# Attention chunk pipeline: state sums taken two chunks late and key additions held back

## The chip, the cores and the metric

One Trainium2 chip, one program on its 8 cores (two dies of four). Each core works on its own: there is no communication between cores. The metric is the device time in microseconds of the slowest core. Per core there are TensorE (matmuls, from here on PE), VectorE (DVE), ScalarE (ACT), GpSimd (POOL) and SyncE (SP), which only issues DMAs here. Each takes its instructions in the order in which they are written, and semaphores tie them together.

## The reference, cut to what matters

```
x = x + attention(layernorm(x))     # x: 2 x 2048 x 512, 16 query heads, 4 key/value heads of 128
x = x + ffn(layernorm(x))           # 512 -> 2048 -> 512, 4-bit weights with scales, low-rank terms

# attention is linear attention with decay: per head, over chunks of tokens,
q, k = rope(x @ wq), rope(x @ wk);  v = x @ wv
state = decay(chunk) * state + (k * decay)^T @ v      # a 128x128 state per head
o     = mask * (q @ k^T) @ v + (q * decay) @ state
```

## The kernel before, in words

Every core owns 512 tokens (4 chunks of 128, numbers 12 to 15), and goes through the 12 chunks that precede them only for their contribution to the state. All products that matter are of 32-bit values, each split into a high part (fp32r) and a low part (the rest), and `split_product` (lines 192 to 196) multiplies low by high, high by low, and high by high: three matmuls for one.

The first stage is a loop over the 16 chunks. It ends near 150 us of the span; queries, scores, the output projection and the feed-forward layers come after it and are hardly touched. For chunk n, the stage does this:

- DVE takes the layer norm's statistics (`statistics`), makes scale and offset (`norm_scale`; POOL does it for groups 3, 4 and 5, chunks 4 to 9), ACT takes the square root (`root`) and applies them (`normalize`).
- PE transposes the chunk (`transpose_x`, called T(n) below, line 619). ACT casts the high part out of the bank (`high_of_transposed`), DVE subtracts for the low part (`low_of_transposed`).
- PE multiplies by the key weights (`keys`, K(n)) and the value weights (`values`, V(n)): 12 matmuls each, 384 columns wide up to chunk 7, 512 from chunk 8 on.
- DVE multiplies the keys by cosine and sine (`rotate_keys`, lines 974 to 976), POOL adds the two halves (`add_keys`, line 1462), ACT casts (`high_keys`), DVE subtracts (`low_keys`, line 984).
- ACT copies the values (`copy_values`), POOL multiplies them by each head's decay in two halves u = 0 and 1 (`decay_values`, line 1480; u = 0 is two operations 512 wide, u = 1 is 128 wide at chunk 0 and grows to two of 512 from chunk 10 on), ACT casts (`high_decayed`, line 1266), DVE subtracts (`low_decayed`, line 989). There is one buffer for each u, so `decay_values(n, u)` waits for the state sums of n - 1.
- PE adds the chunk to the states (`state_sums`, S(n)), again in the halves u = 0 and u = 1.

The order on each engine is written out by hand. On PE before the change it is K(n), T(n+1), V(n), S(n-1); from chunk 12 on a transpose of keys (Tk(n)) stands between the halves of S(n-1). On DVE a step is: rotate n, low_decayed of n-1 (both halves), low of the transposed n+1, low_keys n, then statistics or norm_scale. On ACT: high_decayed of n-1, high of the transposed n+1, copy_values n, high_keys n, normalize n+2, and in steps 7 to 10 a cast of a query weight. On POOL: add_keys n, decay_values n, perhaps norm_scale, and in steps 7 to 10 the low part of that query weight (`low_weight`, line 1443), which needs ACT's cast. Before the loop stands a prologue that splits the eight key and value weights while they arrive, and warms the PE clock up with matmuls on ones (line 827).

In the feed-forward part `whole_weight` builds a weight from its 4-bit integers (`stage`), its scales and the low-rank product. For the first `POOL_TILES` weights ACT subtracts 7.5 (`center_stage`) and POOL multiplies by the scales (`scale_weight`); for the others DVE does both in one operation (line 1067).

Of the kernel before, what the change touches and what calls it, by code (L numbers as in the profile page):

```python
# [40 lines left out]
KT = D // P  # L41
# [81 lines left out]
POOL_TILES = 4  # L123
FIRST_UPS = 4
WARM_UPS = (8, 4)
# [82 lines left out]
def program(nc, ctx, dram):  # L208
# [163 lines left out]
    LOW_ON_DVE = (0, 1, 4, 5)  # L372
# [94 lines left out]


# [9 lines left out]
    def _(sp):  # L478
# [98 lines left out]
        for t in range(TASKS):  # L577
# [11 lines left out]
            if t == 10:  # L589
                sp.wait_ge(q_scaled, H)  # L590
                sp.wait_ge(q_rotated, H)
                for i in range(POOL_TILES):
                    load_piece(FFN_FIRST + i)
            if t == 13:
                for i in range(POOL_TILES, FFN_AHEAD):
# [16 lines left out]
    def _(pe):  # L612
# [18 lines left out]
        def project_by_token(out, n, first):  # L631
            hi, lo = xt(n)
            c0 = live_col(n)
            for kt in range(KT):
# [8 lines left out]
        def keys(n):  # L643
            pe.wait_ge(tr_lo_ready, TR_USE["x", n] + 1)
            if n >= 1:
                pe.wait_ge(k_rotated, n)
            project_by_token(bank_k, n, 0).then_inc(kproj_ready, 1)
# [185 lines left out]
        for n in range(CHUNKS):  # L833
            keys(n)
            if n != 1 and n + 1 < CHUNKS:
                transpose_x(n + 1)
            values(n)
            if n == 1:
                transpose_x(2)
# [4 lines left out]
            elif n >= 1:  # L844
                state_sums(n - 1)
# [42 lines left out]
    def _(dve):  # L888
# [19 lines left out]
        def norm_scale(i):  # L908
# [4 lines left out]
            dve.wait_ge(std_ready, on_dve(i))  # L913
            dve.reciprocal(ln_r0[:, cols], ln_std[:, cols]).then_inc(ln_chain, 1)
# [37 lines left out]
        def rotate_keys(n):  # L952
# [20 lines left out]
            src, dst, other = halves(bank_k[:, :]), halves(k_tok[n % 2][2]), halves(rot_b(n))  # L973
# [120 lines left out]
        high_weight(1)  # L1094
        low_of_transposed(("x", 0))
        low_weight(1)
# [4 lines left out]
        for n in range(CHUNKS):  # L1101
            if n > PRE_CHUNKS:
                decay_sums(n - PRE_CHUNKS - 1, 0)
            if 2 <= n <= PRE_CHUNKS:
                rotate_keys(n)
            if n >= 1:
                low_decayed(n - 1, 0)
            if not 2 <= n <= PRE_CHUNKS:
                rotate_keys(n)
            if n > PRE_CHUNKS:  # L1110
                decay_sums(n - PRE_CHUNKS - 1, 1)
            if n >= 1:
                low_decayed(n - 1, 1)
            if n + 1 < CHUNKS:
                low_of_transposed(("x", n + 1))
            if n == 0:
                statistics(2)
                norm_scale(2)
            if n == 1:
                statistics(3)  # L1120
            if n == CHUNKS - 1:
                low_last_values()
            if n >= PRE_CHUNKS:
                low_of_transposed(("k", n))
            if n < CHUNKS - 1:
                low_keys(n)
# [3 lines left out]

            if n >= 2 and n + 4 < CHUNKS:
                if n % 2 == 0:
                    statistics(ln_group_of(n + 4))
                elif ln_group_of(n + 3) not in LN_ON_POOL:
                    norm_scale(ln_group_of(n + 3))

# [70 lines left out]
    def _(act):  # L1207
        def root(i):
            cols = slice(LN_GROUPS[i][0], LN_GROUPS[i][-1] + 1)
            act.wait_ge(var_ready, on_dve(i))  # L1210
            act.activation(ln_std[:, cols], ln_ve[:, cols], ACT.Sqrt).then_inc(std_ready, 1)
# [125 lines left out]
        act.wait_ge(warm, 2)  # L1337
# [4 lines left out]
        normalize(0)  # L1342
        high_of_transposed(("x", 0))
        high_weight(2)
        high_weight(3)
        root(1)
        high_weight(4)
        normalize(1)
        for p in range(5, 2 * KT):
            high_weight(p)  # L1350
        high_of_transposed(("x", 1))
        for n in range(CHUNKS):
            if n > PRE_CHUNKS:
                copy_sums(n - PRE_CHUNKS - 1, 0)
            if n >= 1:
                high_decayed(n - 1, 0)
            if n > PRE_CHUNKS:
                copy_sums(n - PRE_CHUNKS - 1, 1)
# [276 lines left out]
```

## Time and profile before

| | |
|---|---|
| median of 3 runs | 369.88 us (369.4 to 370.16) |
| the profiled execution | 368.23 us, its span 366.4 us on the slowest core (core 5) |
| spans of the eight cores | 365.7 to 366.4 us |
| busy: PE, PE weight load, DVE, ACT, POOL | 97%, 81%, 76%, 50%, 69% |
| granted PE clock, mean | 0.998 to 1.000 |
| DMA | 39.60 MB, mean 108 GB/s |

Time in the tables and rows is from the span's start. A matmul's end is modelled, and matmuls overlap: the distance between the starts of two matmuls is what one costs (0.173 us at 384 columns, 0.227 us at 512), not the duration in its row. Where PE waits for something, the distance is longer.

### The profile page before, as it was taken

The numbers are of one execution on the slowest core, as the hardware profiler recorded it, in microseconds if no ns is written. First come the engines' busy times: TensorE is split into PE (matmuls) and PEld (weight loads), VectorE is DVE, ScalarE is ACT, GpSimd is POOL, SyncE is SP. The second block draws the span as 40 slices with busy tenths as digits, with TensorE's granted clock in tenths as the row PEclk, the third lists the DMA queues.
The fourth block names the chain that finished last, engine by engine and source line by source line (L and its number), as shares of the span: only waits on it lengthen the run. The fifth ranks groups of instructions, "written<-read, shape, count | busy, mean of one in ns | idle before, by whom it ended". The sixth has DMA issues, their size and how long they took to land.

```text
span 366.4 us, 5177 instructions; the slowest of 8 cores (365.7 to 366.4 us)
## 1 busy us (share of the span) xinstructions
PE 354.4 (97%) x1748; PEld 297.9 (81%) x1748; DVE 277.1 (76%) x451; ACT 184.8 (50%) x318; POOL 253.6 (69%) x205
## 2 busy tenths in 40 slices
PE   8799899999999999999999999999999999999996
PEld 6588789777788887778888888888898888888884
DVE  3898778898989993987675556636999987889812
ACT  3455556455547766876645554454545333232310
POOL 0568678888878883975742765664248999999950
PEclk9999999999999999999999999999999999999999
DMA  7994000001000340662152424499627999878503
GB/s 182 283 318 159 0 4 0 2 0 57 3 0 0 61 141 0 157 189 60 28 144 88 114 57 88 133 194 197 109 52 138 198 251 203 183 168 180 66 0 114
DMA packets 23641, 39.60 MB, mean 108 GB/s; under 512 B 3136, under 2 KB 5952, under 8 KB 23616
## 3 DMA queue, kind: packets, MB, share of 16 engines
q1 hardware_dynamic: 23616, 39.28, 45.3%
q8 instruction: 14, 0.23, 0.3%
q14 instruction: 11, 0.09, 0.1%
HBM read 38.22 MB, written 1.05 MB: 107 GB/s over the span
## 4 chain that ended last, share of the span: by engine, by line
PE 76%; DVE 13%; POOL 4%; issue 4%; ACT 3%; DVEq 0%; POOLq 0%
PE bank_st L194 13%; PE bank_st L196 12%; PE bank_st L195 12%; DVE arena_r L989 4%; PE bank_tr L715 4%; PE bank_k L194 3%; PE bank_k L196 3%; PE bank_k L195 3%; PE bank_tr L194 3%; PE bank_tr L195 3%; PE bank_tr L196 3%; PE bank_v L194 3%; PE bank_v L196 3%; PE bank_v L195 3%; POOL arena L1480 2%
## 5 line engine op out<-in xcount | busy, mean ns | idle before, releaser
L1443 POOL TENSOR_TENSOR w_ring_r<-w_ring,w_ring_r 128x512 fp32r<-128x512 f32 (+1 forms) x68 | 92.3, 1372 | 42.9 <-ACT w_ring_r L1231 42.5
L1480 POOL TENSOR_TENSOR arena<-arena,k_decay 128x512 f32<-128x512 f32 (+3 forms) x52 | 54.4, 1073 | 14.0 <-PE bank_st L196 13.4
L1231 ACT CAST w_ring_r<-w_ring 128x512 fp32r<-128x512 f32 (+1 forms) x71 | 41.9, 609 | 37.5 <-DVE w_ring L1071 37.4
L989 DVE TENSOR_TENSOR arena_r<-arena,arena_r 128x1024 fp32r<-128x1024 f32 (+6 forms) x30 | 39.4, 1344 | 0.6 <-ACT arena_r L1266 0.5
L1067 DVE SCALAR_TENSOR_TENSOR w_ring<-arena,w_ring 128x512 f32<-128x512 int32 x28 | 38.6, 1378 | 0.0
L1266 ACT CAST arena_r<-arena 128x1024 fp32r<-128x1024 f32 (+6 forms) x30 | 25.5, 870 | 24.8 <-POOL arena L1480 24.8
L194 PE MATMUL bank_st<-xt_own_r,w_ring_r 128*128 128x512 f32 (+1 forms) x96 | 34.3, 358 | 0.0
L195 PE MATMUL bank_st<-xt_own_r,w_ring_r 128*128 128x512 f32 (+1 forms) x96 | 34.0, 354 | 0.0
L196 PE MATMUL bank_st<-xt_own_r,w_ring_r 128*128 128x512 f32 (+1 forms) x96 | 34.0, 354 | 0.0
L1462 POOL TENSOR_TENSOR arena<-arena,rot 128x384 f32<-128x384 f32 (+1 forms) x16 | 24.9, 1553 | 8.1 <-DVE rot L976 8.0
L1494 POOL TENSOR_TENSOR rot<-rot,arena 128x512 f32<-128x512 f32 x16 | 20.7, 1294 | 12.7 <-ACT rot L1283 12.6
L1513 POOL TENSOR_TENSOR kt_own_r<-kt_own,kt_own_r 128x512 fp32r<-128x512 f32 x16 | 25.1, 1571 | 3.7 <-DVE kt_own_r L1082 3.6
L1044 DVE TENSOR_TENSOR bank_tr<-bank_tr,arena 128x512 f32<-128x512 f32 x16 | 11.1, 696 | 21.0 <-PE bank_tr L196 21.0
L1500 POOL TENSOR_TENSOR states_r<-states,states_r 16x512 fp32r<-16x512 f32 x10 | 13.6, 1364 | 17.4 <-ACT states_r L1307 17.0
L194 PE MATMUL bank_st<-w_ring_r,arena_r 128*128 128x512 f32 x64 | 25.1, 392 | 0.0
L196 PE MATMUL bank_st<-w_ring_r,arena_r 128*128 128x512 f32 x64 | 24.9, 390 | 0.0
L195 PE MATMUL bank_st<-w_ring_r,arena_r 128*128 128x512 f32 x64 | 24.9, 389 | 0.0
L194 PE MATMUL bank_st<-arena_r 128*128 128x512 f32 (+3 forms) x52 | 20.6, 397 | 3.2 <-DVE arena_r L989 2.7
L1082 DVE CAST kt_own_r<-kt_own 128x512 fp32r<-128x512 f32 x16 | 13.2, 822 | 12.1 <-ACT kt_own L1333 12.0
L194 PEld LDWEIGHTS bank_st<-xt_own_r,w_ring_r 128*128 128x128 f32 x96 | 18.1, 189 | 2.9 <-issue 0.3
L196 PEld LDWEIGHTS bank_st<-xt_own_r,w_ring_r 128*128 128x128 f32 x96 | 18.1, 189 | 2.6
L195 PEld LDWEIGHTS bank_st<-xt_own_r,w_ring_r 128*128 128x128 f32 x96 | 18.1, 189 | 2.4
(172 smaller groups left out, 1011.5 us busy)
## 6 DMA issues: line engine op xcount, KB each, us to landing
w_ring<-in_w_attn SPq DMA_DIRECT2D x32, 256.0 KB, 4.2
arena<-in_w_ffn SPq DMA_DIRECT2D x32, 256.0 KB, 5.2
w_ring<-in_w_scale SPq DMA_DIRECT2D x64, 128.0 KB, 5.6
arena<-in_x SPq DMA_DIRECT2D x5, 512.0 KB, 9.1
states<-in_lora SPq DMA_DIRECT2D x10, 256.0 KB, 4.1
w_ring<-in_w_attn SPq DMA_DIRECT2D x8, 192.0 KB, 6.1
x_own<-in_x SPq DMA_DIRECT2D x2, 512.0 KB, 10.1
arena<-in_c_q_decay SPq DMA_DIRECT2D x4, 256.0 KB, 4.9
```

The source lines that it names most:

```text
L194: pe.matmul(out, ll, rh, start=first, stop=False, **how)
L195: pe.matmul(out, lh, rl, start=False, stop=False, **how)
L196: return pe.matmul(out, lh, rh, start=False, stop=last, **how)
L989: dve.tensor_tensor(lo, full, hi.bitcast(F32), ALU.subtract).then_inc(vd_lo_ready, 1)
L1067: dve.scalar_tensor_tensor(w_full(p), stage[u % STAGES].bitcast(I32), CENTER, w_full(p), ALU.subtract, ALU.mult)\
L1231: act.copy(w_hi(p)[:, cols], w_full(p)[:, cols]).then_inc(w_hi_ready, 1)
L1266: act.copy(hi, full).then_inc(vd_hi_ready, 1)
L1443: pool.tensor_tensor(lo, full, hi.bitcast(F32), ALU.subtract).then_inc(w_lo_pool, 1)
L1462: pool.tensor_tensor(k, k, rot_b(n)[:, c0:W], ALU.add).then_inc(k_added, 1)
L1480: ins = pool.tensor_tensor(dst[:, heads, :], v, dec, ALU.mult)
L1494: pool.tensor_tensor(rot_b(hh), rot_b(hh), sin, ALU.mult).then_inc(q_rotated, 1)
L1513: pool.tensor_tensor(lo, full, hi.bitcast(F32), ALU.subtract).then_inc(h_lo_ready, 1)
```

## The change

Nothing of what is computed changes. The order of the first stage is written anew on the four engines:

- PE: S(n-1) after V(n) becomes S(n-2) directly after K(n), for n = 3 to 12. At step 12 S(10) comes after K(12), and S(11) in two halves after V(12) as before. In the prologue K(0), V(0), K(1), V(1) follow each other with T(1) inside V(0), and `keys(1)` writes to the bank of state 0, which isn't in use yet (`key_bank`).
- POOL: in steps 3 to 12 `decay_values(n-1, u)` for both u come first, then a wait until DVE has made the low part of (n-1, 0), then `add_keys(n)`, and then norm_scale and the query weight.
- DVE: low of the transposed n+1 comes ahead of low_decayed n-1.
- ACT: high of the transposed n+1 first, copy_values n between the two high_decayed n-1.
- SP: chunk 1 is loaded behind all four key weights instead of ahead of the fourth.
- 6 warm-up calls instead of 8 ahead of T(0); the low part of weight 7 goes from POOL to DVE; ACT's square root reads the variance and adds epsilon itself, so that it needn't wait for DVE's addition.
- `POOL_TILES` goes from 4 to 6: two more feed-forward weights are centered on ACT and scaled on POOL.

```diff
-POOL_TILES = 4
+POOL_TILES = 6
-WARM_UPS = (8, 4)
+WARM_UPS = (6, 4)
-    LOW_ON_DVE = (0, 1, 4, 5)
+    LOW_ON_DVE = (0, 1, 4, 5, 7)
...
+    def key_bank(n):
+        assert starts_at[0] >= 3
+        return bank_st[0] if n == 1 else bank_k
...
         for p in range(KT):
-            if p == KT - 1:
-                load_x(1)
             load_piece(p)
+        load_x(1)
...
@@ PE @@
-        for n in range(CHUNKS):
+        keys(0)
+        project_by_token(bank_v, 0, KT, range(KT // 2))
+        transpose_x(1)
+        project_by_token(bank_v, 0, KT, range(KT // 2, KT)).then_inc(vproj_ready, 1)
+        keys(1)
+        values(1)
+        transpose_x(2)
+        state_sums(0, (0,))
+        keys(2)
+        state_sums(0, (1,))
+        transpose_x(3)
+        values(2)
+        for n in range(3, CHUNKS):
             keys(n)
-            if n != 1 and n + 1 < CHUNKS:
+            if n <= PRE_CHUNKS:
+                state_sums(n - 2)
+            if n + 1 < CHUNKS:
                 transpose_x(n + 1)
             values(n)
...
-            elif n >= 1:
-                state_sums(n - 1)
@@ DVE @@
+        for n in range(3, PRE_CHUNKS + 1):
+            rotate_keys(n)
+            low_of_transposed(("x", n + 1))
+            for u in range(2):
+                low_decayed(n - 1, u)
+            if n == PRE_CHUNKS:
                 low_of_transposed(("k", n))
-            if n < CHUNKS - 1:
-                low_keys(n)
+            low_keys(n)
@@ ACT @@
-            act.wait_ge(var_ready, on_dve(i))
-            act.activation(ln_std[:, cols], ln_ve[:, cols], ACT.Sqrt).then_inc(std_ready, 1)
+            act.wait_ge(ln_chain, ln_chain_before(("statistics", i)) + 2 * len(LN_GROUPS[i]))
+            act.activation(ln_std[:, cols], ln_mv[:, cols, 1], ACT.Sqrt, bias=ln_eps[:, 0:1]).then_inc(std_ready, 1)
...
+        for n in range(3, PRE_CHUNKS + 1):
+            high_of_transposed(("x", n + 1))
+            high_decayed(n - 1, 0)
+            copy_values(n)
+            high_decayed(n - 1, 1)
...
+            high_keys(n)
+            if n == PRE_CHUNKS:
                 high_of_transposed(("k", n))
-            if 2 <= n < CHUNKS - 2:
-                normalize(n + 2)
+            normalize(n + 2)
             if 7 <= n < 11:
                 high_weight(2 * KT + n - 7)
@@ POOL @@
+        for n in range(3, PRE_CHUNKS + 1):
+            for u in range(2):
+                decay_values(n - 1, u)
+            pool.wait_ge(vd_lo_ready, 2 * (n - 1) + 1)
             add_keys(n)
+            if n % 2 == 1 and ln_group_of(n + 3) in LN_ON_POOL:
+                norm_scale(ln_group_of(n + 3))
+            if 7 <= n < 11:
+                low_weight(2 * KT + n - 7)
```

## Rows read from the trace of the kernel before

**Rows 1.** The page: span, and its first section (busy us, share, instructions).
```profile
span 366.4 us, 5177 instructions; the slowest of 8 cores (365.7 to 366.4 us)
PE 354.4 (97%) x1748; PEld 297.9 (81%) x1748; DVE 277.1 (76%) x451; ACT 184.8 (50%) x318; POOL 253.6 (69%) x205
```

**Rows 2.** Windows: stretch, its us, busy us of PE PEld DVE ACT POOL, PEclk, DMA, GB/s.
```profile
9.96:31.83 21.87, 19.16 (x104) 16.44 (x103) 18.59 (x47) 11.13 (x24) 14.03 (x17) 1.00 0.95 303
31.83:67.28 35.45, 33.31 (x188) 30.51 (x188) 28.67 (x50) 19.62 (x34) 26.22 (x29) 1.00 0.01 5
67.28:111.64 44.36, 43.71 (x202) 34.70 (x202) 39.87 (x71) 24.55 (x39) 37.87 (x30) 1.00 0.04 13
```

**Rows 3.** Timeline of PE: start, us, engine, line, operation; first matmuls of K(11), T(12), S(10), K(12).
```profile
92.78 0.39 PE L194 MATMUL bank_k<-w_ring_r,arena_r 128*128 128x512 f32 x1
...
95.50 0.60 PE L619 MATMUL bank_tr<-ident,arena 128*128 128x128 f32 x4
...
98.78 0.47 PE L194 MATMUL bank_st<-arena_r 128*128 128x512 f32 x1
...
102.41 0.39 PE L194 MATMUL bank_k<-w_ring_r,xt_own_r 128*128 128x512 f32 x1
```

**Rows 4.** Timeline of the prologue; in brackets the idle time before and its releaser.
```profile
7.96 0.60 PE L619 MATMUL bank_tr<-ident,arena 128*128 128x128 f32 x4
...
8.59 0.59 ACT L1244 CAST arena_r<-bank_tr 128x512 fp32r<-128x512 f32 x1 [1.87 <-PE bank_tr L619]
...
9.21 0.69 DVE L950 TENSOR_TENSOR arena_r<-bank_tr,arena_r 128x512 fp32r<-128x512 f32 x1 [2.61 <-ACT arena_r L1244]
...
14.50 0.66 PE L619 MATMUL bank_tr<-ident,arena 128*128 128x128 f32 x4 [1.45 <-ACT arena L1222]
```

**Rows 5.** DMA issues of 3.5 to 4.9, then 6.3 to 6.8 us: count, KB, us to landing.
```profile
w_ring<-in_w_attn SPq DMA_DIRECT2D x3, 192.0 KB, 6.4
w_ring<-in_w_attn SPq DMA_DIRECT2D x2, 192.0 KB, 7.0
```

**Rows 6.** Timeline of POOL, steps 10 and 12.
```profile
87.11 1.29 POOL L1443 TENSOR_TENSOR w_ring_r<-w_ring,w_ring_r 128x512 fp32r<-128x512 f32 x1
88.56 2.20 POOL L1462 TENSOR_TENSOR arena<-arena,rot 128x512 f32<-128x512 f32 x1 [0.16 <-DVE rot L976]
...
110.02 4.49 POOL L1480 TENSOR_TENSOR arena<-arena,k_decay 128x512 f32<-128x512 f32 x4 [1.05 <-PE bank_st L196]
114.47 2.29 POOL L1486 TENSOR_TENSOR v_own_r<-arena,v_own_r 128x512 fp32r<-128x512 f32 x1
116.93 1.28 POOL L1462 TENSOR_TENSOR arena<-arena,rot 128x512 f32<-128x512 f32 x1 [0.18 <-DVE rot L976]
```

**Rows 7.** Groups of ACT by shape, 30 to 112 us: count, busy us, mean ns, idle before.
```profile
L1266 ACT CAST arena_r<-arena 128x1024 fp32r<-128x1024 f32 x12 | 12.6, 1054 | 20.3 <-POOL arena L1480 20.3
L1222 ACT ACTIVATE arena<-arena,ln_nmr,ln_rstd 128x512 f32<-128x512 f32 x8 | 6.5, 816 | 0.0
...
L1249 ACT CAST arena_r<-arena 128x512 fp32r<-128x512 f32 x5 | 3.1, 625 | 0.7 <-POOL arena L1462 0.7
```

**Rows 8.** Timeline of DVE: low parts of decayed values, statistics, first operation of a rotation.
```profile
22.09 1.22 DVE L989 TENSOR_TENSOR arena_r<-arena,arena_r 128x1024 fp32r<-128x1024 f32 x1
...
76.43 1.27 DVE L898 BATCH_NORM_STATS2 ln_stats<-x_own 128x6 f32<-128x512 f32 x2
...
78.70 0.68 DVE L974 TENSOR_TENSOR arena<-bank_k,arena 128x512 f32<-128x512 f32 x1
...
88.40 3.18 DVE L989 TENSOR_TENSOR arena_r<-arena,arena_r 128x1024 fp32r<-128x1024 f32 x2
...
113.73 1.86 DVE L989 TENSOR_TENSOR arena_r<-arena,arena_r 128x1024 fp32r<-128x1024 f32 x1
```

**Rows 9.** Waits of PE, 260 to 300 us: total, times, longest; a row of DVE's timeline.
```profile
PE bank_v L765 <- DVE w_ring L1071: 0.8, 1, 0.8
...
275.61 0.43 DVE L1082 CAST kt_own_r<-kt_own 128x512 fp32r<-128x512 f32 x1
```

More of the change, by code:

```diff
@@ L591, in _ @@
                 sp.wait_ge(q_rotated, H)
-                for i in range(POOL_TILES):
+                for i in range(STAGES):
                     load_piece(FFN_FIRST + i)
             if t == 13:
-                for i in range(POOL_TILES, FFN_AHEAD):
+                for i in range(STAGES, FFN_AHEAD):
                     load_piece(FFN_FIRST + i)
@@ L629, in transpose_k, with project_by_token @@
             mm.then_inc(tr_ready, 1)
-        def project_by_token(out, n, first):
+        def project_by_token(out, n, first, kts=range(KT)):
             hi, lo = xt(n)
             c0 = live_col(n)
-            for kt in range(KT):
+            for kt in kts:
                 if n == 0:
@@ L1100, in _ @@
         low_weight(5)
[L1101 to L1123, printed above, removed]
+        rotate_keys(0)
+        low_weight(7)
+        low_of_transposed(("x", 1))
+        statistics(2)
+        norm_scale(2)
+        low_keys(0)
+        low_decayed(0, 0)
+        low_of_transposed(("x", 2))
+        rotate_keys(1)
+        low_decayed(0, 1)
+        statistics(3)
+        rotate_keys(2)
+        low_decayed(1, 0)
+        low_keys(1)
+        low_of_transposed(("x", 3))
+        low_decayed(1, 1)
+        low_keys(2)
+        statistics(4)
+        for n in range(3, PRE_CHUNKS + 1):
[4 more added lines that the diff above has]
+            if n == PRE_CHUNKS:
                 low_of_transposed(("k", n))
-            if n < CHUNKS - 1:
-                low_keys(n)
+            low_keys(n)
             if n == 3:
@@ L1135, in _ @@
                     norm_scale(ln_group_of(n + 3))
+        for n in range(PRE_CHUNKS + 1, CHUNKS):
+            decay_sums(n - PRE_CHUNKS - 1, 0)
+            low_decayed(n - 1, 0)
+            rotate_keys(n)
+            decay_sums(n - PRE_CHUNKS - 1, 1)
+            low_decayed(n - 1, 1)
+            if n + 1 < CHUNKS:
+                low_of_transposed(("x", n + 1))
+            else:
+                low_last_values()
+            low_of_transposed(("k", n))
+            if n < CHUNKS - 1:
+                low_keys(n)
         dve.wait_ge(xn_ready, CHUNKS)
@@ L1527, in _ @@
                 low_weight(p)
[L1528 to L1529 removed]
+        add_keys(0)
+        for u in range(2):
+            decay_values(0, u)
+        decay_values(1, 0)
+        add_keys(1)
+        decay_values(1, 1)
+        norm_scale(3)
+        add_keys(2)
+        for n in range(3, PRE_CHUNKS + 1):
+            for u in range(2):
+                decay_values(n - 1, u)
+            pool.wait_ge(vd_lo_ready, 2 * (n - 1) + 1)
+            add_keys(n)
+            if n % 2 == 1 and ln_group_of(n + 3) in LN_ON_POOL:
+                norm_scale(ln_group_of(n + 3))
+            if 7 <= n < 11:
+                low_weight(2 * KT + n - 7)
+        for n in range(PRE_CHUNKS, CHUNKS):
+            if n > PRE_CHUNKS:
+                add_keys(n)
             if n < CHUNKS - 1:
```

90 lines of the change are left out of this document (48 added, 42 removed).

## The prediction

> **What bounds the kernel now.** I read the page first: PE is busy 97% of the span, no other engine over 76% [rows 1]. So time is the sum of PE's work plus the holes in it, and the change can only move holes. Then I read windows over the first stage. From K(0) at 9.96 to K(3) at 31.83 PE shows 2.7 us idle in 21.87; from there to K(8) at 67.28 2.1 us in 35.45; from K(8) to K(13) at 111.64 0.65 us in 44.36 [rows 2]. The last figure is too small, since ends of matmuls are modelled. Starts are safer: K(11) takes 95.50 - 92.78 = 2.72 us for 12 matmuls, 0.227 each, and S(10), also 12 matmuls, 102.41 - 98.78 = 3.63 us, so 0.9 us is a hole [rows 3]. Measured so, in distances above 0.173 us for a matmul of 384 columns and 0.227 of 512, holes are about 4.7 us up to K(3), 3.4 from K(3) to K(8), and 2.0 to K(13). The timeline shows PE there waiting for low parts of decayed values, made by a DVE that is busy 39.87 of 44.36 us beside a POOL busy 37.87 [rows 2]. The reader should take from these rows that both are nearly full, and that much of it is waiting: L989, 1024 wide, takes 1.22 us alone and 1.86 when it starts at 113.73 inside a POOL decay that ends at 114.51 (110.02 + 4.49), after which it runs 1.08 [rows 6, 8]. POOL's next operation waits in turn, 2.29 us in place of about 1.3 [rows 6]. The key addition is 1.28 alone and 2.20 behind DVE's L989 [rows 6, 8]. The two engines don't run such operations at the same time.
>
> At this place two rules of the Trainium skill speak for something else. "Advanced Engine Details and Errata", section VectorE Performance Modes, has GpSimd blocked by, and blocking, VectorE instructions in a two-port mode; "VectorE: DVE Perf Modes", in its perf-mode tier table, has fp32 tensor_tensor in the 1x mode. By these L989 would not wait, which makes the rival "no port waits" below; the rows above disagree, and "GPSIMD Engine Reference", section Specifications, which counts instructions with two SBUF inputs among those in contention, goes with the rows.
>
> **The change, prologue.** The two warm-up calls less let T(0) start at about 6.8 instead of 7.96 (ACT's normalized chunk is there at 6.7), at half clock at first, since the clock rose at 7.4. ACT first casts weight 2, which lands at 7.5. So high of T(0) runs at 7.95 instead of 8.59, and K(0) starts at 9.35 instead of 9.96, by the same steps of 0.6, 0.7 and 0.1 us [rows 4]. I count 0.6 gained. The low part of weight 1 is now ahead of it, so K(0) has no hole and ends at 11.4 (12.9 before). Weights 6 and 7 land at 12.8 and 13.4 (issued 5.9 and 6.3 plus 7.0 [rows 5]); that bounds V(0), in two holes of 0.8, to end at 15.7. K(1) and V(1) run on to 19.85. T(2) needs normalize(2), which ACT does behind the cast of decayed (0,0): 20.4. S(0,0) 21.0 to 22.4, K(2) to 24.6, T(3) to 25.3, V(2) to 27.4. K(3) needs the low part of T(3), and DVE has that behind low_decayed(1,0) and low_keys(1), which hang on POOL's decay (22.8 to 24.8), the held-back ACT cast behind high of T(3) (to 27.15), L989 (to 28.4) and 0.5: K(3) at 29.6, a hole of 2.2. Before it is 31.83, but with S(1) done (1.75 us of PE). Net: 0.5 us ahead.
>
> **Steps 3 to 7.** Write P for the start of POOL's first decay of a step. What hangs on it is one chain: two decays 2.05 (4.49 for four [rows 6]), ACT's cast 1.05 [rows 7], DVE's subtraction 1.2 [rows 8], key addition about 1.0 at this width, ACT's cast of keys 0.5 and normalize(n+2) 0.8 [rows 7], four hand-overs of about 0.1: T(n+2) at P + 7.1. P itself is 0.4 after the first half of S(n-2). On PE from that half's end to T(n+2) stand the second half 0.45, T and V 2.5, K 2.1 and S(n-1) 1.8: 6.8 us. So T waits for the chain, 0.4 to 0.6 a step, and POOL's norm_scale (2.2 us, steps 3 and 5) delays the next P. Worked through in order of time, with DVE's statistics (1.5 a pair [rows 8]) ahead of the next rotation: T(4) 33.5, T(5) 40.3, K(5) 43.1, T(6) 48.0, K(6) 51.1, K(7) 57.4, T(8) 62.4, K(8) 65.7. Before, K(8) starts at 67.28 with one more sum of 2.0 done. The step's old holes are replaced by new ones of the same size: 0.4 us behind by here.
>
> **Steps 8 to 12.** The addition is 1.3 now, and in steps 7 to 10 POOL has the low weight (1.3) at the step's end, for which ACT casts (0.6) only after normalize. That closes a loop through POOL itself. For step 8: 2.05 decays, 0.05, ACT 1.05, 0.05, DVE 1.15, then 0.6 because DVE takes its second low part first and the held addition waits behind it, addition 1.3, 0.05, cast 0.5 and normalize 0.7 (distances between starts are 0.1 below the durations of [rows 7]), weight cast 0.6, hand-over 0.2, low weight 1.3: 9.65 us from P to the next P. PE's own step is 8.2. In step 9 u = 1 is 0.35 + 1.04 wide, the first low part waits 0.2 for POOL's running decay and the addition 0.8: 10.0. In step 10 the waits are 0.5 and 0.9: 10.4. Step 11 has no weight, but 0.9 and 1.15 of waits: 7.8. So P goes 71.3, 80.95, 91.0, 101.4, 109.2, and T(10) 79.0, T(11) 89.05, T(12) 99.45, T(13) 110.55, while before T(12) was at 95.50 [rows 3], with S(10) after it in both. Step 12 has S(10) and S(11): after V(12) (to 113.65) PE waits for a DVE that has low_keys(11), norm_scale, rotation 12 (1.3, whose first operation is 0.68 [rows 8]) and low T(13) before it: low (11,0) at 116.1 less up to 0.7 if low_keys(11) finds POOL free; then the held addition behind low (11,1), Tk(12), second half: K(13) at 119.8 to 120.5 against 111.64 [rows 2]. I take the lower end, +8.2 us, as the port wait it leaves out is the least certain.
>
> From K(13) on the orders are those of before, and POOL starts on chunk 12 about 1.9 us ahead of K(13), as before 1.6 (110.02 against 111.64 [rows 2, 6]): no further loss, 0 to 0.5.
>
> **Small parts.** The square root read from the variance saves 0.25 a group where it is on the path; it is in the times above. POOL_TILES removes two operations of DVE (0.7 and 1.8), but the only hole there, 0.8 us, hangs on a DVE chain that starts with the high part of hidden(0) at 275.61 [rows 9], which waits for PE: 0, between -0.3 and +0.5 (if POOL's two scalings of 1.3 get in the way).
>
> **Sum.** The profiled execution is 368.23 us with a span of 366.4; the shift of 8.2 makes 376.4. The median lies 1.65 above the profiled one: 369.9 + 8.2 = 378.1. Lower bound: no port wait at all in steps 8 to 12. Then the loop is 9.15 each time, T(13) at 105.6, K(13) at 113.6: +2.0. Upper bound: each of nine steps has 0.3 more of hand-overs on its loop: +10.9. I stay near the first, as the rows with waits (1.86, 2.20, 2.29) are of these very operations.
>
> **Rivals.**
> 1. *No port waits* (or the orders dodge them): 369.9 + 2.0 = 371.9, up to 375 if half of them remain. For it: whether DVE's second low part gets in ahead of the addition is decided by 0.1 us in step 8. Against: from step 9 ACT has its cast done 0.2 us before DVE is free.
> 2. *The latency is hidden, as two chunks of slack suggest*: faster. If POOL's loop stays under PE's step (it would have to be at most 8.2, so 1.5 less than I add up; e.g. the weight not waited for), no hole is left in steps 3 to 11 but those of the prologue (4.4) and 1.9 at step 12, against 10.1 of before, and 0.6 from the start: 369.9 - 4.4 = 365.5. For it: S(n-2) behind K(n) has its inputs 1 us before it needs them from step 8 on, and DVE's order is good for K. Against: sums aren't what waits in my chain, T(n+2) is.
> 3. *Losses and gains cancel*: 369.9. For it: steps 3 to 7 do so.
>
> **How the numbers follow.** Forecast (375 to 381) 0.60; rival 1 (371 to 375) 0.18; rival 2 (364 to 369.1) 0.15; rival 3 (369.1 to 371) 0.07. A measurement of this kernel tells 0.2%, 0.7 us, from no change. Faster 0.15, within 0.2% 0.04, slower 0.81. The range 371.2 to 381 leaves out rivals 2 and 3 and nothing else of size.
>
> **What would show it.** POOL's first decay of steps 8 to 12 coming 9.6 to 10.4 us after the other; POOL idle ahead of L1462 (the held wait) and ahead of L1443; PE idle ahead of T (L619 waiting for ACT's normalize) from 0.5 to 1 us in steps 4 to 12, where before it waited for L989; K(3) near 29.6 and K(13) near 120. I'm wrong if K(13) starts before 113: then POOL's loop is shorter than added up, which L1443's and L1462's starts would tell.

## The result, and the profile after

The changed kernel takes 377.83 us (median of 4 runs, 377.13 to 380.18); the kernel before, run beside it, 370.02 (369.4 to 370.24). The ratio is 1.0224, with a 95% interval of 1.0202 to 1.0247: slower by 7.8 us. The forecast was 378.1. The 370.02 is 1.8 us above the medians of the same kernel in the four later calls (368.14 to 368.26), which bears on the forecast's base, below. One run of the third experiment, 398.52 us, fell in a slower state in which two cores ran at a mean clock of 0.92, and the ratios leave it out.

The profiled execution took 377.73 us. First its page, span and busy time, to set against [rows 1]:

```profile
span 375.9 us, 5190 instructions; the slowest of 8 cores (373.7 to 375.9 us)
PE 357.6 (95%) x1744; PEld 300.0 (80%) x1744; DVE 266.8 (71%) x450; ACT 187.3 (50%) x320; POOL 249.1 (66%) x206
```

PE did the same work and is 95% busy where it was 97%: holes came in. POOL and DVE, the engines that the waits hang on, were busy for less time than before (249.1 against 253.6, 266.8 against 277.1), so they weren't given more work: what grew is waiting. The windows, to set against [rows 2]: K(0) at 9.44 to K(3), from there to 69.20, which is 2.55 us behind K(8) at 66.65, and on to K(13); a fourth over a later stretch (columns: stretch, its us, busy us of PE, PEld, DVE, ACT, POOL, granted PE clock, DMA share, GB/s), core 6:

```profile
9.44:30.73 21.29, 16.86 (x94) 15.05 (x94) 17.89 (x46) 11.03 (x21) 12.01 (x15) 1.00 0.94 295
30.73:69.20 38.47, 36.03 (x196) 32.39 (x197) 25.26 (x50) 19.37 (x33) 23.71 (x29) 1.00 0.05 18
69.20:118.80 49.60, 44.39 (x202) 34.15 (x200) 35.42 (x71) 26.41 (x42) 34.72 (x30) 1.00 0.04 11
...
155.00:175.00 20.00, 20.00 (x90) 16.91 (x89) 16.82 (x28) 14.06 (x26) 15.03 (x12) 0.87 0.56 164
```

K(3) starts at 30.73, 1.1 us earlier than before, but one sum of 1.7 us is still owed. The third stretch is where the time goes: 5.2 us without a busy PE in 49.60 (PE is busy all through the 2.55 us from K(8) to 69.20, so this is all the idle time since K(8)), against 0.65 in 44.36 before. K(13) starts at 118.80 (111.64 before): 7.2 of the 9.5 us by which the spans differ. The rest comes behind K(13), where the clock falls, as in the fourth row; more on it below.

What POOL waited for, 31 to 119 us (total us, times, longest), the first lines of the waits:

```profile
POOL arena L1506 <- DVE arena_r L1004: 16.0, 10, 2.0
POOL w_ring_r L1487 <- ACT w_ring_r L1258: 7.7, 4, 2.0
POOL arena L1524 <- PE bank_st L196: 5.4, 4, 3.5
```

L1506 is the key addition (L1462 before), L1487 the query weight's low part (L1443), L1524 the decay (L1480), L1004 DVE's low part of decayed values (L989). Before, the first two waits didn't exist, and POOL's long wait was for the state sums:

```profile
POOL arena L1480 <- PE bank_st L196: 11.4, 11, 3.0
```

One turn of POOL's loop, in the timeline (start, us, engine, line, operation, and in brackets idle time and who ended it), and DVE's operations beside it:

```profile
89.83 1.30 POOL L1487 TENSOR_TENSOR w_ring_r<-w_ring,w_ring_r 128x512 fp32r<-128x512 f32 x1 [1.95 <-ACT w_ring_r L1258]
91.08 3.61 POOL L1524 TENSOR_TENSOR arena<-arena,k_decay 128x512 f32<-128x512 f32 x4
95.85 1.94 POOL L1506 TENSOR_TENSOR arena<-arena,rot 128x512 f32<-128x512 f32 x1 [1.16 <-DVE arena_r L1004]
99.75 1.30 POOL L1487 TENSOR_TENSOR w_ring_r<-w_ring,w_ring_r 128x512 fp32r<-128x512 f32 x1 [1.96 <-ACT w_ring_r L1258]
101.00 4.04 POOL L1524 TENSOR_TENSOR arena<-arena,k_decay 128x512 f32<-128x512 f32 x4
106.20 2.34 POOL L1506 TENSOR_TENSOR arena<-arena,rot 128x512 f32<-128x512 f32 x1 [1.16 <-DVE arena_r L1004]
...
94.23 2.40 DVE L1004 TENSOR_TENSOR arena_r<-arena,arena_r 128x1024 fp32r<-128x1024 f32 x2 [0.49 <-ACT arena_r L1293]
104.16 3.22 DVE L1004 TENSOR_TENSOR arena_r<-arena,arena_r 128x1024 fp32r<-128x1024 f32 x2 [1.24 <-ACT arena_r L1293]
```

From 91.08 to 101.00 is one turn, 9.92 us, and no TensorE stands in it: decays, ACT's cast and DVE's low part of them, the held addition, ACT's cast of the keys and its normalize, the cast of the weight, its low part on POOL, the next decays. 3.1 us of the turn is POOL idle. What PE waited for, 9 to 119 us, then the rows of its waits in the prologue:

```profile
PE bank_k L194 <- DVE arena_r L965: 4.1, 5, 1.9
PE bank_tr L623 <- ACT arena L1249: 2.7, 7, 0.7
PE bank_st L194 <- DVE arena_r L1004: 2.7, 4, 1.5
PE bank_v L194 <- DVE w_ring_r L954: 1.6, 1, 1.6
PE bank_v L194 <- POOL w_ring_r L1487: 0.7, 1, 0.7
...
13.37 0.44 PE L194 MATMUL bank_v<-w_ring_r,arena_r 128*128 128x384 f32 x1 [1.55 <-DVE w_ring_r L954]
30.73 0.44 PE L194 MATMUL bank_k<-w_ring_r,arena_r 128*128 128x384 f32 x1 [1.86 <-DVE arena_r L965]
```

T waits seven times for ACT's `normalize` (L623 for L1249), where it did twice before, both in the prologue; K waits six times for the low part of its rows (L965), where it never did. The waits of sums for decayed values are no longer than before, 2.7 us in four places where it was 2.7 in five:

```profile
PE bank_st L194 <- DVE arena_r L989: 2.7, 5, 0.9
```

Three of the four, 2.2 us, now stand in step 12. What TensorE newly waits for are rows whose scaling stands behind POOL's loop.

### The profile page after: what moved, and what is told of

Same layout as the page of the kernel before. It is cut to its first block, busy times and chain, and to the rows that moved or that the text cites. A ratio compares the mean times of both kernels' runs of the same rounds, so it can differ in the third digit from the quotient of the medians.

```text
span 375.9 us, 5190 instructions; the slowest of 8 cores (373.7 to 375.9 us)
## 1 busy us (share of the span) xinstructions
PE 357.6 (95%) x1744; PEld 300.0 (80%) x1744; DVE 266.8 (71%) x450; ACT 187.3 (50%) x320; POOL 249.1 (66%) x206
## 4 chain that ended last, share of the span: by engine, by line
PE 70%; POOL 9%; DVE 8%; issue 5%; ACT 4%; DMA 2%; SPq 1%; DVEq 0%; POOLq 0%
PE bank_st L194 12%; PE bank_st L195 11%; PE bank_st L196 11%; POOL arena L1524 4%; PE bank_tr L719 4%; DVE arena_r L1004 4%; POOL arena L1506 4%; PE bank_k L194 3%; PE bank_tr L194 3%; PE bank_tr L195 3%; PE bank_tr L196 3%; PE bank_k L195 3%; PE bank_k L196 3%; ACT arena_r L1293 3%; PE bank_v L194 3%
## 5 line engine op out<-in xcount | busy, mean ns | idle before, releaser
L1487 POOL TENSOR_TENSOR w_ring_r<-w_ring,w_ring_r 128x512 fp32r<-128x512 f32 (+1 forms) x67 | 91.0, 1371 | 48.2 <-ACT w_ring_r L1258 47.7
L1258 ACT CAST w_ring_r<-w_ring 128x512 fp32r<-128x512 f32 (+1 forms) x71 | 42.1, 608 | 39.5 <-DVE w_ring L1086 36.9
L1524 POOL TENSOR_TENSOR arena<-arena,k_decay 128x512 f32<-128x512 f32 (+3 forms) x52 | 51.5, 1017 | 12.3 <-PE bank_st L196 11.4
L1004 DVE TENSOR_TENSOR arena_r<-arena,arena_r 128x1024 fp32r<-128x1024 f32 (+6 forms) x30 | 33.8, 1149 | 10.1 <-ACT arena_r L1293 10.0
L1082 DVE SCALAR_TENSOR_TENSOR w_ring<-arena,w_ring 128x512 f32<-128x512 int32 x26 | 36.1, 1389 | 0.0
L1506 POOL TENSOR_TENSOR arena<-arena,rot 128x384 f32<-128x384 f32 (+1 forms) x16 | 22.1, 1383 | 16.5 <-DVE arena_r L1004 16.0
L194 PE MATMUL bank_st<-w_ring_r,arena_r 128*128 128x512 f32 (+1 forms) x68 | 26.6, 391 | 0.0
L196 PE MATMUL bank_st<-w_ring_r,arena_r 128*128 128x512 f32 (+1 forms) x68 | 26.5, 390 | 0.0
L195 PE MATMUL bank_st<-w_ring_r,arena_r 128*128 128x512 f32 (+1 forms) x68 | 26.5, 390 | 0.0
L999 DVE TENSOR_TENSOR arena_r<-arena,arena_r 128x384 fp32r<-128x384 f32 (+1 forms) x15 | 10.9, 727 | 15.0 <-ACT arena_r L1276 15.0
L194 PEld LDWEIGHTS bank_st<-xt_own_r,w_ring_r 128*128 128x128 f32 x96 | 18.3, 191 | 2.9 <-issue 0.3
L194 PE MATMUL bank_k<-w_ring_r,arena_r 128*128 128x384 f32 (+1 forms) x44 | 16.5, 374 | 4.1 <-DVE arena_r L965 4.1
```

The costliest lines, as they stand in the source:

```text
L194: pe.matmul(out, ll, rh, start=first, stop=False, **how)
L195: pe.matmul(out, lh, rl, start=False, stop=False, **how)
L196: return pe.matmul(out, lh, rh, start=False, stop=last, **how)
L1004: dve.tensor_tensor(lo, full, hi.bitcast(F32), ALU.subtract).then_inc(vd_lo_ready, 1)
L1082: dve.scalar_tensor_tensor(w_full(p), stage[u % STAGES].bitcast(I32), CENTER, w_full(p), ALU.subtract, ALU.mult)\
L1258: act.copy(w_hi(p)[:, cols], w_full(p)[:, cols]).then_inc(w_hi_ready, 1)
```

## The experiments

The runs were made on four chips. On them the kernel before took 368.26, 368.19, 368.16 and 368.14 us (medians of each call), so times of different calls can be set side by side. Times below are medians, ratios are to the kernel before of the same call.

**The cast of the query weight ahead of the keys' cast.** The changed kernel with, in ACT's loop,

```
+            if 7 <= n < 11:
+                high_weight(2 * KT + n - 7)
             high_keys(n)
             ...
             normalize(n + 2)
-            if 7 <= n < 11:
-                high_weight(2 * KT + n - 7)
```

> The changed kernel (377.8 us) with one edit: in steps 7 to 10 ACT casts the query weight ahead of high_keys and normalize instead of behind them, so that POOL's low part of it needn't wait. Loop theory (POOL's own loop through ACT's late cast sets steps 8 to 11): POOL's idle time ahead of that low part, 1.95 us four times in the changed kernel, goes; the distance of its first decays falls from 9.3 to 9.9 to about 8.2 (PE's own step) and K(13) comes 3 to 4.5 us earlier: 373.3 to 374.8. Port theory (POOL and DVE are simply full and block one another): POOL only does the same work sooner, under 1 us gained, 377 or more.

Measured: 372.36 us (372.03 to 372.69), ratio 1.0112 (1.0097 to 1.0128). That is 0.9 us under the expected stretch, which was reckoned from 377.8; against the 376.46 that the unaltered kernel takes in a later call (fifth experiment) it is 4.1 less, within the 3 to 4.5 expected. POOL's wait for L1258 (7.7 us) is gone from the trace, and its first decays come 8.3 to 8.8 us apart instead of 9.3 to 9.9. The held addition still waits as much as before:

```profile
POOL arena L1506 <- DVE arena_r L1004: 16.4, 10, 2.0
POOL arena L1524 <- PE bank_st L196: 11.6, 9, 5.1
```

**The hold taken out.** The changed kernel without one wait of POOL ahead of `add_keys(n)`; the addition only needs the rotated keys:

```
-            pool.wait_ge(vd_lo_ready, 2 * (n - 1) + 1)
             add_keys(n)
```

> The changed kernel with one edit: POOL doesn't wait for DVE's low part of the decayed values ahead of add_keys. Loop theory: the addition comes 1.2 to 2 us earlier in each step from 3 to 12, and with it the cast of keys and normalize(n+2), for which PE's transpose waits; the cost is that DVE's low part waits behind the addition by up to 1.3, which has slack since sums come two chunks late. 372 to 374. Port theory (the hold pays because it keeps the addition and DVE's subtraction apart): DVE's lows get 1 us longer each, no gain or slower, 377.5 to 380.

Measured: 371.31 us (370.61 to 372.0), ratio 1.0088 (1.0069 to 1.0108), a little under the expected stretch. POOL waits for ACT's weight cast as before and for PE's sums, no longer for DVE:

```profile
POOL arena L1524 <- PE bank_st L196: 18.3, 8, 5.1
POOL w_ring_r L1487 <- ACT w_ring_r L1258: 8.2, 4, 2.2
```

**The sums one chunk late again, hold kept.**

```
             keys(n)
-            if n <= PRE_CHUNKS:
-                state_sums(n - 2)
+            if n == 3:
+                state_sums(1)
             ...
             values(n)
-            if n >= PRE_CHUNKS:
+            if n < PRE_CHUNKS:
+                state_sums(n - 1)
+            else:
```

> The changed kernel with the sums one chunk late again: S(n-1) behind V(n) in steps 3 to 11 (S(1) once behind K(3)), everything else as changed, the held addition too. Loop theory: between a sum's first half and T(n+2) stand 8.9 us of PE work instead of 6.8 in steps 3 to 7, so T no longer waits there (3 us gained), step 12 has one sum instead of two (2 us), but steps 8 to 10 stay at POOL's loop of 9.3 to 9.9: 372.5 to 374.5. If the two-chunk lateness is harmless and all loss is the held addition: within 1 us of 377.8.

Measured: 382.77 us (382.5 to 398.52), ratio 1.0393 (1.0375 to 1.041). This expectation fell, and to the wrong side: taking the lateness out costs 5 us more than the 377.83, and 6.3 more than the 376.46 of the fifth experiment, beside which the kernel before took the same 368.2. Part of it is clock: the slowest cores of this profile (1, 2 and 4) ran at half clock near 31, 41 and 123 us and have a mean of 0.985 to 0.987; the one core at 1.000 ends at 376.7, where the full-clock cores of the unaltered kernel end at 372.8 to 373.0. PE's waits of this kernel (its lines stand two lower, L1006 is L1004):

```profile
PE bank_st L194 <- DVE arena_r L1006: 10.8, 15, 2.0
```

So the sums wait 15 times, where those of the kernel before wait five, and POOL's held addition waits 21.1 us in place of 16.0. I had taken the lateness for neutral; the runs after this one ask what it is worth.

**The other use of POOL_TILES alone.** The kernel before with `POOL_TILES = 6` and the two calls of `center_stage` and `scale_weight` as the change has them.

> The kernel before with POOL_TILES at 6 and the casts and scalings of the two weights where the change puts them. My step says 0 (-0.3 to +0.5): 369.7 to 370.5, since the hole of about 1 us near 280 hangs on hidden(0). A rival, that DVE's two dropped operations (0.7 and 1.8 us) shorten the path, gives 369.0 to 369.3.

Measured: 368.22 us, ratio 0.9995 (0.9986 to 1.0005). The part is worth nothing that the runs resolve.

**The changed kernel once more, on another chip.**

> The changed kernel, unaltered, beside the kernel before on the chip of this call, so that the other runs can be priced on one chip. Theory (POOL's loop of 9.3 to 10 us a chunk in steps 8 to 12 costs 7.2 us until the last keys, and a spell of granted clock 0.81 behind it costs 2.3 us in the profiled execution alone): if the clock spell belongs to the kernel, 377 to 379 and again a stretch below 1.0 between 140 and 230 us; if it belongs to that execution, 375 to 377 with 1.0 throughout behind 140 us. Rival: the chip, not the kernel, sets the spell, and the kernel before then shows it too on the same chip.

Measured: 376.46 us (376.13 to 376.83), ratio 1.023 (1.0214 to 1.0245). The stretch at 0.81 isn't there: the clock is 1.00 between 155 and 175 us, and from K(13) to the end of the span core 6 takes 254.8 us, what core 5 took before (366.4 - 111.64). But the loss against before is 8.3 us, not smaller, and that shows what I had overlooked. The cores:

```profile
core 0: 373.0 us, clock 1.000
core 1: 373.6 us, clock 0.995
core 2: 372.9 us, clock 1.000
core 3: 372.8 us, clock 1.000
core 4: 374.2 us, clock 0.995
core 5: 374.2 us, clock 0.995
core 6: 374.3 us, clock 0.995
core 7: 374.2 us, clock 0.995
```

Windows of core 0 and then core 6 (same columns as above) over the stretch that has the hole ahead of K(3):

```profile
26.00:36.00 10.00, 8.13 (x48) 7.54 (x47) 7.64 (x18) 4.39 (x8) 6.20 (x9) 1.00 0.56 181
...
26.00:36.00 10.00, 8.13 (x39) 7.41 (x38) 6.08 (x13) 3.77 (x8) 4.64 (x8) 0.83 0.55 179
```

Same hole, same busy PE, but nine matmuls fewer on core 6: five of eight cores ran about 3.4 us at half the clock (1.2 of 2.4 GHz) soon after K(3) had begun. On core 0 the step from K(3) to K(4) takes 36.59 - 30.14 = 6.45 us, on core 6 37.88 - 29.86 = 8.02. So the spell costs about 1.55 us (1.5 to 1.6 over the cores), and as the metric is the slowest core, one core that has it is enough. By K(13) the three cores without it stand at 118.2 on average and the five with it at 119.4, where the cores of the kernel before stood at 111.3: 6.9 and 8.1 us later. In the first profile cores 0, 1, 4 and 5 had this spell (K(3) to K(4) 7.97 to 7.99 us). Core 6, the slowest there, didn't; it lost its time to the clock of 0.81, more often than cores 0 to 5 did.

**No hold and the early cast together.** Both first edits.

> The changed kernel without POOL's wait for the low halves of the previous decayed values ahead of its key addition, and with ScalarE's cast of weights 8 to 11's first halves ahead of its cast of the keys. Theory (POOL's loop is the sum of its work and of its waits for two other engines, and each of the two edits takes one wait out): without the hold 371.3 and with the early cast 372.4 were measured on a kernel at about 377.8, 6.5 and 5.4 less; both together leave POOL with only its work of some 8.3 us a chunk, TensorE's 8.5 us a chunk becomes the bound, and the time is 368 to 370.5, the same as before. Rival: the two waits are in turn the same slack, one edit takes what the other would; then 370.5 to 371.5.

Measured: 369.63 us (369.18 to 369.88), ratio 1.0038 (1.0026 to 1.0051). The time is in the stretch that the theory gave. Of POOL's two waits 2.9 us for ACT are left (and it waits 18.6 us for PE's sums, as an engine does that isn't the bound). Against the 376.46 of the unaltered kernel the two edits are worth 5.15 and 4.1 alone, and 6.8 together: they overlap by 2.4 us.

```profile
core 3: 367.0 us, clock 0.994
core 4: 365.6 us, clock 1.000
core 5: 366.4 us, clock 0.994
core 6: 365.2 us, clock 1.000
```

Here cores without the clock spell already end ahead of the kernel before (365.7 to 366.4), and the slowest (368.0) has it.

The medians hide one thing. They are those of the slowest core, and the slowest cores don't have the same spells in each kernel. Without the hold alone, TensorE waits 2.05 us in step 12 for a low half of decayed values (0.86 with both edits), and on cores 1, 2, 4 and 6 a second spell at half clock follows, between 107 and 113 us. Over all runs, the cores whose mean clock is 0.998 or more end at 372.5 us (unaltered), 368.5 (early cast), 366.3 (no hold) and 365.6 (both), means of 9 to 18 spans. So at full clock the hold is worth 6.2 us, the early cast 4.0, both 6.9: with the hold gone the early cast brings 0.7. The other 1.0 of the 1.7 us between the medians of the second and the sixth experiment goes with the second spell. In what the loop costs, the rival (one edit takes most of what the other would) was nearer than the theory of two waits that add up.

**Sums one late, no hold.**

> The changed kernel with the sums of steps 3 to 11 one chunk late again, behind the values, and without the hold: what is left of the change is the order of the first three chunks. Theory (the run at 382.8 was slow because the held addition needs the decayed values' low halves, which stand ahead of it by less when sums are one chunk late): 368.5 to 371.5. Rival (it is the new order in itself, sums one chunk late behind the new opening, that is slow): 375 to 383.

Measured: 381.42 us (379.78 to 381.92), ratio 1.0353 (1.0333 to 1.0373). The rival was right: the hold isn't what made one-late sums slow. PE's waits, 9 to 125 us:

```profile
PE bank_st L194 <- DVE arena_r L1006: 11.3, 11, 2.1
PE bank_k L194 <- DVE arena_r L967: 1.9, 1, 1.9
```

**Chunk 3's low half first, beside both edits.** In all the kernels above that have the new opening (all but that of the fourth experiment) TensorE stands some 1.9 us ahead of K(3), waiting for this low half. DVE's prologue:

```
         rotate_keys(2)
+        low_of_transposed(("x", 3))
         low_decayed(1, 0)
         low_keys(1)
-        low_of_transposed(("x", 3))
         low_decayed(1, 1)
```

> The run without the hold and with the early cast, and besides VectorE's low half of chunk 3's transposed rows ahead of the low halves of chunk 1's decayed values and keys. In the run without this, that low half started at 28.42 though ScalarE had its high half at 25.83, and TensorE stood 1.86 us ahead of chunk 3's keys; 1.3 us later, five of eight cores ran some 3.4 us at half the granted clock and ended 0.8 to 2.8 us behind the three that did not (365.2 to 365.7). Theory (that hole starts the clock spell, and the opening's lead is kept since POOL and TensorE now both need 8.5 us a chunk): chunk 3's keys start 1.5 to 2 us earlier, no spell at 30 us on any core, and the time is 366 to 368, under the kernel before. Rival (the loop is bound by POOL or VectorE and takes the lead back; the spell has another cause): 369 to 370 with the spell still on some cores.

Measured: 365.86 us (365.72 to 366.6), ratio 0.9936 (0.9922 to 0.995): faster than both kernels. The first matmul of K(3) on core 5, in the run without this edit and then with it:

```profile
29.15 0.45 PE L194 MATMUL bank_k<-w_ring_r,arena_r 128*128 128x384 f32 x1 [1.86 <-DVE arena_r L965]
```

```profile
26.99 0.33 PE L194 MATMUL bank_k<-w_ring_r,arena_r 128*128 128x384 f32 x1
```

And the stretch from 26 to 36 us on that core, without and with:

```profile
26.00:36.00 10.00, 8.14 (x39) 7.32 (x38) 6.08 (x14) 3.63 (x7) 4.64 (x7) 0.83 0.54 175
```

```profile
26.00:36.00 10.00, 9.82 (x57) 9.24 (x56) 7.88 (x16) 6.66 (x13) 8.44 (x10) 1.00 0.54 176
```

PE is busy 9.82 of 10 us, and the clock is 1.00 in this stretch on all eight cores (five of eight had 0.83 without the edit). K(13) comes at 109.0 on average over the cores, 2.3 us ahead of the kernel before (111.3), which is the whole of the gain; on core 5 it comes at 107.81.

**The same move alone,** in the changed kernel with its hold and late cast.

> The changed kernel with that one move of VectorE alone (hold and late cast stay). Theory (POOL's loop of 9.3 to 10 us a chunk from step 8 on sets the time, and it starts from chunk 3's keys and sums, which come up to 2 us earlier): 374.5 to 376 against 376.5 for the changed kernel on this chip. Rival (POOL's loop is tied to something later than chunk 3, as the hold and the sums of chunk 1): 376.5.

Measured: 373.41 us (372.92 to 373.84), ratio 1.0142 (1.0128 to 1.0156), 3.05 less than the changed kernel. That is 1 us more than the expectation allowed, and it adds up: K(13) starts 2.0 us earlier than on the cores of the unaltered kernel that had full clock (116.2 on average against 118.2), so POOL's loop kept the whole of the filled hole, and no core has the clock spell at 30 us, which cost the slowest ones 1.2 more by K(13). One core (core 1) has such a spell in the prologue instead, where TensorE waits 1.8 us for the low part of a weight (L1487), and is the slowest. A hole of this size doesn't bring the spell each time: core 2 of the eighth experiment has the same wait, 1.88 us, and full clock behind it. POOL's two waits, 16.0 and 7.7 us, stand in its trace unchanged to the tenth.

**What the two-chunk lateness is worth.** The fastest kernel with sums one chunk late (the diff of the third experiment).

> The fastest kernel so far (no hold, early cast, chunk 3's low half first, 365.9) with one thing changed back: in steps 3 to 11 the sums come one chunk late, behind the values, as in the kernel before. Theory (the two-chunk lateness is worth much here, because the changed kernel's ScalarE casts the second half of the decayed values only behind the copy of the chunk's values: those sums then wait 1.1 to 2.1 us behind every product of values, 11 times and 11.3 us in all in the run at 381.4): 371 to 377, with TensorE's waits for the low halves of the decayed values back at some 10 us. Rival (what was slow in the two runs with sums one late was the hold, the late cast and the hole at chunk 3, all gone here): 366 to 368.

Measured: 377.44 us (377.16 to 377.76), ratio 1.0252 (1.0237 to 1.0268): 11.6 us slower than with sums two late. Some 10 us of that are there at full clock (cores with a mean of 0.998 or more end at 373.4 on average, against 363.4); the rest is a spell at half clock that three cores of this profile have between K(3) and K(4), behind a wait of 2.1 us for S(2). PE waits for the low halves of the decayed values as in the third experiment:

```profile
PE bank_st L194 <- DVE arena_r L1006: 10.8, 12, 2.1
```

**And with ACT's halves ahead of its copy.** The same, and in ACT's loop

```
             high_decayed(n - 1, 0)
+            high_decayed(n - 1, 1)
             copy_values(n)
-            high_decayed(n - 1, 1)
```

The loop is that of steps 3 to 12, so the edit covers all of these, not the steps 3 to 7 that the expectation names.

> The same with sums one late, and in steps 3 to 7 ScalarE casts both halves of the decayed values ahead of its copy of the chunk's values, which is where the kernel before has them. Theory (that order is what makes sums one chunk late slow): in steps 3 to 7 TensorE's wait ahead of the sums goes, 4 to 6 us less than its pair, 366 to 371. Rival (the wait belongs to the later steps or to POOL's decay, which waits for the same sums): within 1 us of its pair.

Measured: 375.54 us (375.47 to 375.64), ratio 1.0201 (1.0184 to 1.0218): 1.9 us less than its pair, not 4 to 6. The order of that cast is a small part. One turn of this kernel's timeline on core 5 shows the chain:

```profile
53.66 2.82 POOL L1526 TENSOR_TENSOR arena<-arena,k_decay 128x512 f32<-128x512 f32 x3 [0.47 <-PE bank_st L196]
55.99 0.56 DVE L991 TENSOR_TENSOR arena<-bank_k,arena 128x384 f32<-128x384 f32 x1 [3.44 <-PE bank_k L196]
...
56.43 0.59 ACT L1273 CAST arena_r<-bank_tr 128x512 fp32r<-128x512 f32 x1 [3.81 <-PE bank_tr L623]
56.91 1.47 ACT L1295 CAST arena_r<-arena 128x1024 fp32r<-128x1024 f32 x2
...
58.00 1.72 DVE L1006 TENSOR_TENSOR arena_r<-arena,arena_r 128x1024 fp32r<-128x1024 f32 x2 [0.27 <-ACT arena_r L1295]
...
59.40 0.47 PE L194 MATMUL bank_st<-arena_r 128*128 128x512 f32 x1 [0.90 <-DVE arena_r L1006]
```

Sums end, decays (2.8 us), casts, low halves, sums: the decays may only start when the previous sums have left the buffer, so with sums one late this chain has to fit into one chunk, and a step takes 7.5 to 7.7 us (K(6) at 53.71, K(7) at 61.40 on core 5) where PE's own work in the step is 6.4. ACT stood idle 3.81 us and then cast the transposed rows first, DVE 3.44 us. The kernel before has the same chain, with these casts ahead of the transposed rows', and needs 6.7 to 7.6 us a step. With sums two late the step takes 6.5 to 7.0 us (the fastest kernel's K(4) to K(8)). How much of the remaining gap to the kernel before is the order of the transposed rows alone wasn't tried.

## Why the prediction was right, and where it wasn't

The time came within 0.3 us of the forecast. Its main mechanism, a loop through POOL without PE, was shown by taking its waits out: with either of them gone a step from K(8) to K(12) takes 7.9 to 8.7 us, TensorE's own pace. The closeness of the number is in part luck. Steps 8 to 12 were priced 2 us too dear; 1.1 us more in the prologue and the clock, which wasn't in the sum at all, made up for that.

| step | forecast | measured (core 6) |
|---|---|---|
| K(0) starts | 9.35 | 9.44 |
| V(0) ends | 15.7 | 16.96 |
| T(2), S(0,0) | 20.4, 21.0 | 21.60, 22.27 |
| K(3), and the hole ahead of it | 29.6, 2.2 | 30.73, 1.86 |
| T(8), K(8) | 62.4, 65.7 | 63.27, 66.65 |
| POOL's first decays, steps 8 to 12 | 71.3, 80.95, 91.0, 101.4, 109.2 | 72.17, 81.51, 91.08, 101.00, 108.50 |
| T(13), K(13) | 110.55, 119.8 | 109.96, 118.80 |
| K(13) to the end, against before | 0 to +0.5 | +2.3 |

**Prologue: right in kind, V(0) mis-sized.** I counted two holes of 0.8 in V(0). The second was 0.7, the first 1.6 (L954, the low part of weight 4), and V(0) ended 1.3 us late. From there everything is late by 1.1 to 1.3 us, up to K(3). "0.5 us ahead" (with the owed sum counted) was in truth 0.6 behind on this core; over the eight cores K(3) starts 1.7 us earlier than before on average, with a sum of 1.7 owed: level. The hole ahead of K(3) and its cause were as predicted; the eighth experiment showed the cause by moving the operation I had named.

**Steps 3 to 7: right.** K(3) to K(8) was forecast at 36.1 us and took 35.92.

**Steps 8 to 12: mechanism right, size over.** The turns were forecast at 9.65, 10.05, 10.4 and 7.8, and took 9.34, 9.57, 9.92 and 7.50, all four 0.3 to 0.5 shorter; in step 10 half of the difference is the addition's wait for DVE, 0.65 us (1.94 less 1.29) where I had put 0.9. The held wait and the late weight cast were both in the chain as I said, 16.0 and 7.7 us of POOL's idle time. I had them as terms that add up; at full clock either edit alone takes out most of what both do (sixth experiment), since TensorE's step is the bound as soon as the loop is shorter. From K(8) to K(13) I expected 54.1 and 52.15 passed. The port waits belong to the measured size: the held addition took 1.94 and 2.34 us where it started inside DVE's subtraction, and 1.29 us in step 12, where DVE was idle at its start:

```profile
114.82 1.29 POOL L1506 TENSOR_TENSOR arena<-arena,rot 128x512 f32<-128x512 f32 x1 [1.84 <-DVE arena_r L1004]
```

DVE's next subtraction, of 1024 columns, started inside this addition, at 115.47, and took 1.72 us in place of 1.22: the operation that starts second pays. So rival 1 (no port waits) is out. By the Trainium skill, "Advanced Engine Details and Errata", section VectorE Performance Modes, VectorE's two-port modes and GpSimd block each other. These rows, as those of before [rows 6, 8], show the same for a plain fp32 subtraction with two operands in SBUF.

**From K(13) on: missed in the profiled execution, and the base has it too.** I expected no further loss. In the first profile 2.3 us came on top on core 6, with the clock at 0.81 in four stretches (142 to 147, 158 to 172, 197 to 202, 216 to 221 us). Core 7 had the same four; cores 0 to 5 had only the second, 12 to 15 us long, and took 0.6 to 1.2 us more than before from K(13) to the end. On another chip the same kernel showed 1.00 there and took nothing extra, so for the kernel itself the step holds. For the execution, 368.23 + 8.2 = 376.4 was my figure: the first profile took 377.73, the second 376.13. The 378.1 came about because I started from a median of 369.9 that lay 1.65 above the profiled execution, and took the distance for something that stays. It doesn't: in the four later calls the kernel before takes 368.2, and the changed one 376.46. So both kernels were slower in the first call, by 1.8 and 1.4 us, and the ratio was the same (1.0224 and 1.0230). That the clock took it from the kernel before as well is likely but not shown, as its clocks in that call aren't on record.

**Left out altogether: the clock behind K(3).** I had predicted the hole of 2 us but not that the granted clock falls to half within some 1.4 us of its end. It fell on 4 of 8 cores in the first profile and 5 of 8 in the second, and costs a core about 1.55 us. With it K(13) is 8.1 us late, without it 6.9. So the +8.2 that I forecast as waits alone was, in the second profile, 6.9 of waits and 1.2 of clock on the cores that set the time.

**Small parts:** POOL_TILES 0, as forecast. **Rival 2** (the latency is hidden, faster, 4.4 us less than before) needed turns of at most 8.2. With hold and late cast gone a step takes 8.2 to 8.5 us (the sixth experiment's K(8) to K(12)) and the time was still 1.4 over the kernel before: the hole ahead of K(3) and the clock behind it. With these gone too it is 2.3 under: the sums that come two chunks late do pay. I had written that "sums aren't what waits in my chain"; true for that order, but one-late sums cost the fastest kernel 11.6 us, 10 of them at full clock.

Shown by runs: the two waits in POOL's loop (edits alone and together), the hole ahead of K(3), POOL_TILES, and the worth of the lateness within the new order. Only read from traces: the price of the port waits and the split of V(0)'s loss. That the hole brings the half clock is shown as far as the edit that fills it removes both on all eight cores; why some cores keep full clock behind the same hole stays open. Also open is why the 0.81 came in the first call alone; that the kernel before lost 1.8 us in the same call speaks against a part of the change in it.

## What to carry to other kernels

When work is moved a step later to hide its latency, look for the loop that does not pass the bottleneck engine: a wait added for order (the hold) and a cast behind two others together turned an 8.4 us step into 9.9, and either of them gone was enough to bring it back. Take such a change apart before giving it up: with its faults out the new order is 2.3 us faster than the kernel before, and within it the sums two chunks late are worth some 10 us. And price a hole in TensorE early in a kernel with the clock that follows it, on the slowest core, since one core that falls decides the time; and before an edit is priced by the slowest core, see that the same spells are in both runs.

## What the runs showed of the hardware that I had not expected

- Behind a hole of 1.86 us in TensorE that ends at about 30 us, five of eight cores ran some 3.4 us at half clock and three didn't, though the busy time around it was the same to 0.01 us. With the hole filled (9.82 of 10 us busy) no core did. In the five profiles with sums two late and this hole (the changed kernel twice, the first, second and sixth experiments) it came on 21 of 40 cores; it came on four of eight behind the 2.05 us of step 12 in the second experiment, and on one core behind 1.84 us in the ninth, while a core of the eighth with 1.88 us there kept full clock. The Trainium skill, "TensorE: Matmul & The Clock Gate", section Loop structure matters more than you think, has TensorE stay warm where matmuls follow back-to-back and go cold where a long wait stands between them; the rows agree in kind, on about half of the cores.
- In the first profile of the changed kernel the granted clock fell to 0.81 on all cores for 12 to 15 us from 158 to 161 us on, and on cores 6 and 7 in three more stretches of 4 to 5 us between 142 and 221 us; in the profiles of ten kernels of this study, the unaltered one among them, it is 1.00 on every core between 140 and 240 us. The Trainium skill, same page, Part 1, tells of a peak-current limit that takes a die to 13/16 of the clock when three of its cores or more run dense matmuls, and holds it while the load lasts. The ratio agrees (13/16 is 0.8125); the duration doesn't: TensorE was busy all of the 20 us from 155 to 175 on core 6, and so it was from 181 to 240, and the clock came back after 13 us; in the other runs the same load didn't bring it. The price of 0.81 was less than its ratio: cores 0 to 5 lost 0.6 to 1.2 us over 12 to 15 us of it.
